# Perceiver attention in head pairs: minus the maximum written into PSUM by ScalarE for the first two units of steps 4 to 15, and the products for the next maxima moved behind each unit's scores

## The edit

For units 0 and 1 of the fourth to the fifteenth step of each half, the first product of each head is left out; instead ScalarE copies a 128x1024 SBUF tile holding minus the maximum (`seed`) into the unit's ring slot ahead of its scores, and TensorE's three remaining products accumulate onto it. In halves after the first, only unit 0 of step 8 is seeded, and a unit is seeded only if its slot was last filled whole by scores, so a few more are left as they were. Once a half, behind the second step's scores, a pair of products spreads minus the maximum in a ring slot and ScalarE copies it to the SBUF tile (`spread`). The two `fill` products stand together behind all of a unit's scores, in every unit, and the unit's wait for its ring slot stands at its first score product. Some tiles of statistics are allocated in an inner scope to make room.

```diff
-PLACES = ((0, 0), (0, 1), (0, 0), (0, 2))
-def turns_of(place):
-    lanes = [[(head, m) for m in range(4)] for head in range(2)]
-    for head in range(2):
-        lanes[head].insert(place[head], ("fill", head))
-    return [turn for both in zip(*lanes) for turn in both]
+def turns_of(first, fills):
+    turns = [(head, m) for m in range(first, 4) for head in range(2)]
+    return turns + [("fill", head) for head in range(2) if fills]
...
-                order += produce + [("add", h, i) for i in tiles_of(s - 1)]
+                order += produce + ([("spread", h)] if s == 1 else []) + [("add", h, i) for i in tiles_of(s - 1)]
             order += [("sum", h, s, part) for part in ("first", "second")]
...
+            if 2 <= s < LAST:
+                order += [("seed", h, i) for i in tiles_of(s + 1)[0:1 if s == CHUNKS + 2 and h else 2]]
...
+def seeded_scores(order, entries):
+    asked = {e[1:3] for e in order if e[0] == "seed"}
+    whole = [False, False]
+    out = {}
+    for n, e in enumerate(entries):
+        if e[0] == "scores":
+            if e[1:3] in asked and whole[n % 2]:
+                out[e[1:3]] = len(out) + 1
+            elif e[2] < TILES:
+                whole[n % 2] = True
+        elif e[0] == "shift" or e[0] == "produce" and LAST in (e[2], e[4]):
+            whole[n % 2] = False
+    return out
...
+                def wait_scores(e, h, i):
+                    if (h, i) in seeded:
+                        wait(pe, "seeded", seeded[h, i])
+                    else:
+                        wait_free(e)
...
-                    turns = [(head, m) for m in range(4) for head in range(2)]
-                    if f is not None:
-                        turns = turns_of(PLACES[i % 4])
-                    final = [turn for turn in turns if turn[0] != "fill"][-1]
+                    first = 1 if with_seed else 0
+                    turns = turns_of(first, f is not None)
+                    products = [turn for turn in turns if turn[0] != "fill"]
+                    final = products[-1]
                     for turn in turns:
+                        if turn == products[0]:
+                            wait_scores(e, h, i)
...
+                def spread(e, h):
+                    wait_free(e)
+                    for head in range(2):
+                        last = pe.matmul(slot(e)[:, head, :], one_rows[heads[head], :], q_shift[heads[head], :], start=True,
+                                         stop=True)
+                    last.then_inc(S["made"].sem, 1)
...
+                    elif e[0] == "spread":
+                        wait_made(act, e)
+                        act.activation(seed[:], slot(e), ACT.Copy).then_inc(S["spread"].sem, 1)
+                    elif e[0] == "seed":
+                        if e[1:] in seeded:
+                            entry = scores_entry[e[1:]]
+                            wait_read(act, entry)
+                            wait(act, "spread", e[1] + 1)
+                            act.activation(slot(entry), seed[:], ACT.Copy).then_inc(S["seeded"].sem, 1)
```

More of the change, by code:

```diff
@@ L1781, in perceiver_attention @@
         "cleared", "weights_even", "weights_odd", "wo_even", "wo_odd", "made", "expd", "high", "low", "valued", "qhigh", "qlow", "shifted", "filled", "peaked",
-        "largest", "raw_keys", "first_low", "z_high", "z_low", "wk_high", "wk_low", "negated", "added", "summed", "pooled", "denominated", "inverted", "evacuated", "scaled", "joined")}
+        "largest", "raw_keys", "first_low", "z_high", "z_low", "wk_high", "wk_low", "negated", "spread", "seeded", "added", "summed", "pooled", "denominated", "inverted", "evacuated", "scaled", "joined")}
     order = perceiver_order()
-    ringed = ("queries", "produce", "scores", "shift", "denominators", "output")
+    ringed = ("queries", "produce", "scores", "shift", "spread", "denominators", "output")
     entries = [e for e in order if e[0] in ringed]
@@ L1787, in perceiver_attention @@
     number = {}
-    for kind in ("queries", "scores", "shift", "denominators", "output", "add", "peak", "evacuate", "invert", "scale", "sum",
+    for kind in ("queries", "scores", "shift", "spread", "denominators", "output", "add", "peak", "evacuate", "invert", "scale", "sum",
                  "pool", "split", "split_weights"):
@@ L1797, in perceiver_attention @@
     scored = {e[1:3]: number[e] for e in entries if e[0] == "scores"}
+    scores_entry = {e[1:3]: e for e in entries if e[0] == "scores"}
+    seeded = seeded_scores(order, entries)
     fills = []
@@ L1813, in perceiver_attention @@
         q_shift = k.sb("pair_q_shift", [P, HALF], F32R, ctx=ctx)
+        seed = k.sb("pair_seed", [P, 2, HALF], ctx=ctx)
         z_high = k.sb("pair_z_high", [P, 2, BLOCK], F32R, ctx=ctx)
@@ L1877, in two_steps_back, with wait_read @@
             return (h, s - 2) if s >= 2 else (h - 1, s - 2 + BLOCKS)
+        def wait_read(engine, e):
+            n = place[e] - 2
+            if n < 0:
+                return
+            old = entries[n]
+            if old[0] == "queries":
+                wait(engine, "qlow", number[old])
+            elif old[0] == "produce":
+                if old in first_keys:
+                    wait(engine, "raw_keys", first_keys[old])
+                elif old in highs:
+                    wait(engine, "low", highs[old] - len(first_keys))
+                if old in made_values:
+                    wait(engine, "valued", made_values[old])
+            elif old[0] == "scores":
+                wait(engine, "expd", number[old])
+            elif old[0] == "shift":
+                wait(engine, "shifted", number[old])
+            elif old[0] == "spread":
+                wait(engine, "spread", number[old])
+            elif old[0] == "denominators":
+                wait(engine, "denominated", number[old])
+            elif old[0] == "output":
+                wait(engine, "joined", number[old])
         with nc.Block() as block:
@@ L1892, in wait_free @@
                 def wait_free(e):
[L1893 to L1913, removed]
+                    wait_read(pe, e)
                 def queries(e, h):
@@ L1938, in produce @@
                             last = pe.matmul(slot(e)[0:n, 1, t * P:(t + 1) * P], k.zT[:, a:a + n], wv[:, vg % 2, :],
-                                             start=True, stop=True)
+                                             start=t == 0, stop=True, skip_group_check=t > 0)
                     last.then_inc(S["made"].sem, 1)
@@ L1956, in fill @@
                               stop=True).then_inc(S["filled"].sem, 1)
-                def scores(e, h, i, f):
-                    wait_free(e)
+                def wait_scores(e, h, i):
[3 more added lines that the diff above has]
+                        wait_free(e)
                     if i == 0:
@@ L1965, in scores @@
                         wait_low(pe, h // 2, i // 4)
+                def scores(e, h, i, f):
+                    with_seed = (h, i) in seeded
                     n = parts_of(i)
@@ L1972, in product @@
                         right = (q_shift, q_high[h % 2], q_high[h % 2], q_low[h % 2])[m][heads[head], :]
-                        return pe.matmul(slot(e)[0:n, head, :], left, right, start=m == 0, stop=m == 3)
-                    turns = [(head, m) for m in range(4) for head in range(2)]
-                    if f is not None:
-                        turns = turns_of(PLACES[i % 4])
-                    final = [turn for turn in turns if turn[0] != "fill"][-1]
+                        return pe.matmul(slot(e)[0:n, head, :], left, right, start=m == 0, stop=m == 3,
+                                         skip_group_check=with_seed)
+                    first = 1 if with_seed else 0
+                    turns = turns_of(first, f is not None)
+                    products = [turn for turn in turns if turn[0] != "fill"]
+                    final = products[-1]
                     for turn in turns:
+                        if turn == products[0]:
+                            wait_scores(e, h, i)
                         if turn[0] == "fill":
@@ L2037, in _ @@
                         shift(e, *e[1:])
+                    elif e[0] == "spread":
+                        spread(e, *e[1:])
                     elif e[0] == "denominators":
@@ L2262, in build @@
         k.stat = k.sb("row_statistics", [P, 3, CT + 1])
-        k.bn = k.sb("row_bn_stats", [P, CT + 1, 6])
-        k.moments = k.sb("row_moments", [P, CT + 1, 2])
-        k.shift = k.sb("row_shift", [P, CT + 1])
         k.x = k.sb("x_rows", [P, TT, D])
@@ L2271, in build @@
         with ExitStack() as first:
+            k.bn = k.sb("row_bn_stats", [P, CT + 1, 6], ctx=first)
+            k.moments = k.sb("row_moments", [P, CT + 1, 2], ctx=first)
+            k.shift = k.sb("row_shift", [P, CT + 1], ctx=first)
             k.rows = k.sb("row_parameters", [P, len(ROWS), D], ctx=first)
@@ L2276, in build @@
                 causal_layer(k, A)
```

(2 more changed lines are left out.)

## The program it belongs to

```python
def _L1_xcond_ref(x, latents, shift, scale, ln1_w, ln1_b, ln2_w, ln2_b, Wq, Wkv, Wo):
    x = layer_norm(x, ln1_w, ln1_b)
    lat = layer_norm(latents, ln2_w, ln2_b)
    lat = lat * (1.0 + scale[:, None, :]) + shift[:, None, :]
    q = jnp.einsum('bld,ed->ble', lat, Wq)
    kv_in = jnp.concatenate((x, lat), axis=-2)
    kv = jnp.einsum('bld,ed->ble', kv_in, Wkv)
    k, v = jnp.split(kv, 2, axis=-1)
    q, k, v = (to_heads(q), to_heads(k), to_heads(v))
    attn_scale = 1.0 / np.sqrt(np.sqrt(DIM_HEAD)).astype(np.float32)
    logits = jnp.einsum('bhqd,bhkd->bhqk', q * attn_scale, k * attn_scale)
    w = jax.nn.softmax(logits.astype(jnp.float32), axis=-1).astype(logits.dtype)
    out = jnp.einsum('bhqk,bhkd->bhqd', w, v)
    out = out.transpose(0, 2, 1, 3).reshape(b, n2, INNER)
    return jnp.einsum('ble,de->bld', out, Wo)
```

## Baseline

| What | Value |
|---|---|
| Median of 3 runs | 3471.46 us (3471.07 to 3474.28) |
| The profiled execution's span | 3467.6 us |
| TensorE busy over the span | 3161.2 us (91%) |
| VectorE, ScalarE, GpSimd busy over the span | 71%, 51%, 58% |
| 2192 to 2338 us, inside the third layer: TensorE busy | 145.42 of 146.00 us, granted clock 1.00 |
| The same stretch: VectorE, ScalarE, GpSimd busy | 110.92, 70.34, 93.76 us |

### One profiled run, no edit

The page is one execution under the profiler, slowest core; times in us unless marked ns, Lnnn a source line. Parts: engine busy times, 40 slices in busy tenths (PEclk is TensorE's granted clock), DMA queues, the critical chain, the costliest instruction groups (busy, mean ns, idle before and its releaser), DMA issues. The chain is left out here.

```text
span 3467.6 us, 51309 instructions
## 1 busy us (share of the span) xinstructions
PE 3161.2 (91%) x18553; PEld 1869.9 (54%) x18553; DVE 2477.6 (71%) x4344; ACT 1753.5 (51%) x2179; POOL 2020.0 (58%) x1288
## 2 busy tenths in 40 slices
PE   5979798487459999999999999999999999999998
PEld 3757677233425555555555555555655555555445
DVE  6979898753268777877777777787777778768533
ACT  5758576244224455455455445545545554554442
POOL 3857566111234666666666666666666667666770
PEclk8989899567679999999999999999999999999998
DMA  1000000000400000000000000000000000000001
GB/s 63 1 1 1 1 1 1 12 1 1 145 20 3 1 1 1 4 1 1 4 1 1 1 4 1 1 4 1 1 4 1 1 1 2 1 1 1 1 1 36
DMA packets 20602, 28.49 MB, mean 8 GB/s; under 512 B 5124, under 2 KB 12424, under 8 KB 20232
## 3 DMA queue, kind: packets, MB, share of 16 engines
q1 hardware_dynamic: 19016, 22.09, 1.9%
q0 software_dynamic: 1344, 3.15, 0.3%
HBM read 21.56 MB, written 3.67 MB: 7 GB/s over the span
## 5 line engine op out<-in xcount | busy, mean ns | idle before, releaser
L2065 ACT ACTIVATE pair_probs<-banks 128x1024 f32<-128x1024 f32 (+1 forms) x944 | 966.3, 1027 | 979.5 <-PE banks L1973 927.5
L2128 DVE TENSOR_REDUCE pair_peaks<-banks 128x1 f32<-128x512 f32 (+1 forms) x1800 | 1085.4, 665 | 262.3 <-PE banks L1954 248.3
L2226 POOL TENSOR_TENSOR pair_total_pool<-pair_total_pool,pair_probs 128x1536 f32<-128x1536 f32 x208 | 725.3, 3487 | 627.6 <-DVE pair_total L2142 622.4
L1996 PE MATMUL banks<-pair_probs,pair_values 128*64 128x512 f32 (+1 forms) x3776 | 872.4, 600 | 0.0
L1954 PE MATMUL banks<-pair_k_high,pair_q_high 64*128 64x512 f32 (+1 forms) x1920 | 568.1, 442 | 19.7 <-DVE pair_peaks L2121 10.1
L2215 POOL TENSOR_TENSOR pair_total_pool<-pair_total_pool,pair_probs 128x1024 f32<-128x1024 f32 x224 | 536.8, 2396 | 38.8 <-POOL pair_total_pool L2226 21.3
L2142 DVE TENSOR_TENSOR pair_total<-pair_total,pair_probs 128x512 f32<-128x512 f32 (+2 forms) x464 | 461.2, 994 | 97.5 <-ACT pair_probs L2065 70.1
L1996 PEld LDWEIGHTS banks<-pair_probs,pair_values 128*64 128x64 f32 (+1 forms) x3776 | 248.4, 136 | 469.2 <-issue 381.6
L1973 PE MATMUL banks<-pair_q_shift,pair_one_rows 64*128 64x512 f32 (+1 forms) x1888 | 475.5, 396 | 3.1 <-ACT pair_probs L2065 3.1
L1954 PEld LDWEIGHTS banks<-pair_k_high,pair_q_high 64*128 64x128 f32 x1920 | 262.2, 184 | 350.2 <-issue 202.5
L1973 PE MATMUL banks<-pair_q_high,pair_k_high 64*128 64x512 f32 (+1 forms) x1888 | 426.5, 390 | 0.0
(11 more groups left out here) (335 smaller groups left out, 4051.6 us busy)
## 6 DMA issues: line engine op xcount, KB each, us to landing
expert_w<-in_fc SPq DMA_DIRECT2D x32, 256.0 KB, 3.6
context_rows<-in_ctx SPq DMA_DIRECT2D x10, 320.0 KB, 6.1
dense_w<-in_We SPq DMA_DIRECT2D x2, 1024.0 KB, 9.1
experts_in<-expert_zeros SPq DMA_DIRECT2D x1, 1024.0 KB, 3.8
expert_b<-in_fc_b SPq DMA_DIRECT2D x2, 512.0 KB, 5.0
expert_rows<-experts_in SPq DMA_DIRECT2D x16, 64.0 KB, 1.9
experts_out<-expert_result POOLq DMA_DIRECT2D x4, 256.0 KB, 4.4
row_parameters<-in_rows SPq DMA_DIRECT2D x1, 896.0 KB, 8.0
```

What stands on the lines that cost most here:

```text
L1996: last = pe.matmul(out[heads[head], :], values[0:n, ring_of(h // 2, i // 4), i % 4, heads[head]], probs_of(h, i)[0:n, head, :], start=i == ...
L2065: act.activation(probs_of(h, i)[0:n], slot(e)[0:n], ACT.Exp, scale=1.0 / 8.0).then_inc(S["expd"].sem, 1)
L2128: v.reduce_max(peaks[:, head, t, b:b + 1], fill_bank(f, head)[:, 0:width(b)], axis=AX).then_inc(S["peaked"].sem, 1)
L2226: pool.tensor_tensor(pooled[:], pooled[:], three, ALU.add).then_inc(S["pooled"].sem, 1)
```

## Expected

TensorE's order of work was taken to bound the third layer; 47 us from 190 seeded steps, less 5 for the spread and perhaps 2 for unseeded steps, left about 40: 3430 us, 3396 to 3460 in 8 of 10 cases.

## On the chip

The edit saved 1.8% of the run time.

The changed kernel took 3411.62 us (median of 4 runs, 3408.27 to 3414.31) beside 3471.27 us before: a ratio of 0.9824 with a 95% interval of 0.9812 to 0.9835, or 60 us less. The profiled execution spans 3411.3 us instead of 3467.6.

A forecast was written before the change was run, and what follows sets the result against it.

The forecast's parts named there:

- TensorE's order sets the end: Third layer: TensorE is busy nearly without a gap at full clock; dropping about 360 product pairs alone would gain about 85 us.
- The new limit of a step: Seeded steps: the eighth fill waits for the fifth reduction, so value products start 0.25 us earlier than 5.06, not 0.47.
- the strongest way to a slower kernel: Late fills make VectorE every step's limit, or seeds come after the value products: 190 steps grow 0.2 us, to 3510 us.
- The third unit's wait for the first exponential: Score stretch of a step: the present wait, 0.38 us of idle weight loading, stays about as it is.
- The last step of a half: Given no term of its own: within 190 seeded steps gaining 0.25 us each, 47 us in all.
- The loss of 2 us that the prediction gave the unseeded steps: Steps without seeds in the third layer: they lose perhaps 2 us in all.
- The seeds are ready in time: ScalarE, behind the last exponential and during the value products: two seeds of about 1.05 us fit its 3.7 us idle time.
- The spread: Once a half in the third layer: costs about 0.3 us in each of 16 halves, 5 us.

## Afterwards

### Why the prediction was right, and where it was off

The third layer works in 16 halves (a pair of heads with 512 queries) of 15 steps; a step computes the scores of four units of 128 keys and then multiplies the step before with the values (the value products). The main cause of the measured 60 us is that in the fourth to fourteenth steps TensorE reaches the value products earlier, by both parts of the change together: 0.29 us in each of 165 steps, 48 us. The second cause is the last step of each half, 18 us; the two profiled executions differ by 56 us, so about 10 were lost elsewhere.

Before, the third of a step's four units waited for the ring slot of the first, whose exponential started 1.46 us after the step's start. Now the products for the next maxima (the fills) no longer stand ahead of the first unit's scores, and these have lost the pair that added minus the maximum. So that exponential starts after 1.01 us, and the third unit after 2.08 instead of 2.54. Of these 0.46 us VectorE's reductions of the fills' banks take back 0.2, and the value products start after 4.79 us instead of 5.06.

Both parts are needed. With the fills moved alone the kernel took 3447.5 us, with the seeds alone 3460.1, with both 3411.6: 25, 12.5 and 60 us below the kernel before. With the fills moved alone the first fill stands 1.04 us behind the step's start and the value products 3.98 us behind the first fill, so the end hardly moves (5.02 us). The dropped pair brings the first fill to 0.80, and the value products follow it by 3.99. With only the first unit of each step seeded the first fill stands at 0.81, and the kernel took 3412.8 us: the second unit's dropped products come behind the first fill and bring nothing.

*TensorE's order sets the end.* This held: the gains of the steps, by their starts on TensorE, sum to 62 us, beside the 56 us between the two profiled executions.

*The new limit of a step.* The prediction said that the reductions, beginning later behind the first scores, would leave 0.25 of the 0.47 us that the dropped products are worth: the eighth fill would wait for the fifth reduction until about 4.5 us, and the value products start at 4.8. Measured were 0.29 us on average, the eighth fill's weights loaded at 4.37 us behind a reduction, and value products at 4.79. The limit was the right one: with reductions over half the keys the changed kernel fell by another 43 us, to 3368.9. The kernel before, with the same cut, fell by about 5, to 3468.2, which is within the spread of its runs, and its ordinary steps stayed at 8.65 and 10.47 us: there this wait lay hidden behind the exponential. So VectorE did become the limit of these steps, which the prediction named as the strongest way to a slower kernel, but the steps are shorter all the same. The "TensorEngine Tiling (Array Packing)" page of the Trainium skill says, under "PSUM Bottleneck", that tiling speeds up TensorE but not the evacuation of PSUM. The 43 us agree: VectorE's reading of three banks is what now holds TensorE's two row halves back.

*The third unit's wait for the first exponential "stays about as it is".* This held. The first exponential takes 1.03 us, so it ends 2.49 us after the step's start before and 2.04 after; the third unit starts 0.05 and 0.04 us behind it. Both came forward by 0.46 us, so the idle time ahead of fills that ended with an exponential (115.7 us in 381 places) could disappear without the wait itself being gone. What the step lost again came behind the third unit's start, where the rest of the scores takes 2.71 us instead of 2.52; with reductions over half the keys it takes 2.50.

*The last step of a half.* This term was mis-sized, and it is the main reason for 60 us instead of the forecast 40. The prediction counted the last step as one of 190 seeded steps, at 0.25 us. It brought 1.18 us, 17.8 us in 15 halves where the forecast had 3.8. There four fills had stood together, with a wait of 0.40 us for a reduction, and their new place alone brought 14.6 of the 17.8. The rest of the difference is mainly 0.29 us instead of 0.25 in 165 steps, 6 us. The loss of 2 us that the prediction gave the unseeded steps was about right as a sum: the first and third steps together lost 1.3, but as a gain of 1.7 and a loss of 3.0 in the first step of the last half. There TensorE waited 1.93 us for GpSimd's sums instead of 0.64, and after that its granted clock was 0.50 for a while, the lower of its two levels. With the fills moved alone this step lost 3.0 us too, with the seeds alone 0.1.

*The seeds are ready in time.* This held: a seed took 1.02 us (1.05 was estimated), ScalarE waited 1.9 us in all ahead of them, and two ended within the value products. The code seeds only slots that scores last filled whole. By the page "PSUM — Partial Sum Buffer" of the Trainium skill ("The four PSUM rules"), a product that is not the first of its group adds to what another engine wrote only where an earlier product left a status bit set. No run here shows that bit.

*The spread* was priced at 5 us in 16 halves; the second steps of 15 halves lost 4.6.

### What to carry to other kernels

Ask of a saved product which wait behind it moves, not how long it is: here the first unit's dropped pair was worth all of the seeds' gain and the second unit's none, because VectorE's reductions, which set the step's end, start behind the first unit's scores. Two parts of a change that shorten the same chain can be worth more together than their sum (60 against 37.6 us), so neither should be judged alone. When a wait disappears, look for the one that stood hidden behind it, and price it by making that engine's work shorter in a run of its own.

### What was not expected of the hardware

ScalarE's copy of 128x1024 took the same time into PSUM as out of it, 1.023 and 1.020 us, in 362 and 16 copies. And the same halving of VectorE's reductions was worth about 5 us before the change and 43 after it, at nearly the same share of busy time (71% and 73%): the busy share of an engine said nothing of whether TensorE waited for it.
